# An earlier place for the products with the values in the latent attention loop

**Profiler page.** The page is one execution under the profiler, slowest core; times in us unless marked ns, Lnnn a source line. Parts: engine busy times, 40 slices in busy tenths (PEclk is TensorE's granted clock), DMA queues, the critical chain, the costliest instruction groups (busy, mean ns, idle before and its releaser), DMA issues.

```text
span 3458.3 us, 62176 instructions
## 1 busy us (share of the span) xinstructions
PE 2754.6 (80%) x20957; PEld 1884.8 (55%) x20957; DVE 2404.0 (70%) x6010; ACT 1648.5 (48%) x5709; POOL 762.7 (22%) x871
## 2 busy tenths in 40 slices
PE   3768888888888888858999999999999997588500
PEld 2435555555555555535666666666666665466400
DVE  3548878888878878836777777777777776555444
ACT  2336767666666666723333333333334332476400
POOL 0000000000000000012333333333333332466400
PEclk9869999999999999979999999999999998799855
DMA  7110000001000001024444445444444442455576
GB/s 195 35 31 23 27 25 25 25 27 34 27 25 25 25 26 35 18 85 131 146 151 150 148 145 153 145 150 148 137 150 151 146 145 86 137 173 171 168 232 216
DMA packets 251493, 353.57 MB, mean 102 GB/s; under 512 B 34791, under 2 KB 218258, under 8 KB 246826
## 3 DMA queue, kind: packets, MB, share of 16 engines
q1 hardware_dynamic: 220970, 289.80, 28.0%
q0 software_dynamic: 27072, 57.96, 5.4%
q10 hardware_dynamic: 3136, 1.84, 0.2%
HBM read 193.42 MB, written 160.25 MB: 102 GB/s over the span
## 4 chain that ended last, share of the span: by engine, by line
DMA 19%; PE 13%; DVE 11%; issue 6%; POOL 3%; SPq 2%; ACT 1%; DVEq 0%; POOLq 0%
PE wide L1845 7%; DMA arena<-h_rows 6%; DMA arena<-token_rows 3%; DMA expert_queries<-arena 3%; DMA token_rows<-arena 2%; DMA arena<-expert_queries,qidx 2%; POOL arena L770 2%; DMA arena<-routed_rows 2%; PE wide L1881 2%; DVE arena L1427 1%; DVE arena L1425 1%; DVE arena L1424 1%; DVE stA L1439 1%; DVE st L1475 1%; DVE resid L1484 1%
## 5 line engine op out<-in xcount | busy, mean ns | idle before, releaser
L867 ACT ACTIVATE arena<-arena 128x165 f32<-128x165 f32 x1536 | 646.0, 424 | 226.5 <-DVE arena L1232 226.5
L1226 DVE TENSOR_TENSOR arena<-wide,decay 128x990 f32<-128x990 f32 x256 | 302.5, 1182 | 182.1 <-PE wide L1696 181.1
L1845 PE MATMUL wide<-ow,arena 128*110 128x256 f32 x1536 | 350.4, 386 | 7.4 <-DVE arena L1427 6.0
L1845 PEld LDWEIGHTS wide<-ow,arena 128*110 128x110 f32 x1536 | 267.8, 178 | 78.4 <-DVE arena L1427 17.2
L720 POOL COPY arena<-arena 128x192 f32<-128x192 f32 x128 | 40.8, 348 | 1182.2 <-DVE arena L1248 1182.2
L1232 DVE TENSOR_REDUCE arena<-arena 128x6 f32<-128x990 f32 x256 | 299.9, 1172 | 0.1
L867 ACT ACTIVATION_READ_ACCUMULATOR arena<-arena 128x1 f32 x1536 | 290.7, 189 | 0.0
L1852 PE MATMUL bank_p<-qw,arena 128*110 128x512 f32 x384 | 196.9, 637 | 62.7 <-DVE arena L1326 62.7
L770 POOL DMA_INDIRECT arena<-expert_queries,qidx x192 | 201.3, 1049 | 191.4 <-DMA expert_queries<-arena 143.3
L1243 DVE COPY arena<-bank_h 128x384 f32<-128x384 f32 (+1 forms) x384 | 209.3, 545 | 1.8 <-PE bank_h L1716 0.9
L747 POOL DMA_INDIRECT routed_rows<-xnf,rows_u x192 | 192.2, 1001 | 61.9 <-issue 56.2
(11 more groups left out here) (259 smaller groups left out, 6173.8 us busy)
## 6 DMA issues: line engine op xcount, KB each, us to landing
expert_queries<-arena SPq DMA_DIRECT2D x96, 440.0 KB
masks<-onehot_rows SPq DMA_DIRECT2D x32, 1320.0 KB, 8.1
rel_span<-arena SPq DMA_DIRECT2D x64, 493.5 KB, 4.0
arena<-routed_rows SPq DMA_DIRECT2D x180, 128.5 KB, 2.3
arena<-h_rows SPq DMA_DIRECT2D x64, 330.0 KB
arena<-token_rows SPq DMA_DIRECT2D x64, 330.0 KB
h_rows<-arena SPq DMA_DIRECT2D x32, 330.0 KB
arena<-rel_span SPq DMA_DIRECT2D x128, 82.5 KB
```

The lines of the kernel that those rows point to most:

```text
L867: last = nc.scalar.activation(row, row, ACT.Exp, bias=lmax[:, place, 3 * (j % 2) + s:3 * (j % 2) + s + 1], scale=1.0, accum_out=sums[:, s, ...
L1226: nc.vector.tensor_tensor(lsc[:, place].rearrange("p s (h k) -> p h s k", h=2), both, same, ALU.mult).then_inc(ls_taken, 1)
L1845: i = mm(ACC[j // 2][0:TT, (j % 2) * D:(j % 2 + 1) * D], lhs(j), rhs, start=seq_start and j != 1, stop=last_, skip_group_check=True)
```

**Starting point.**

| what | value |
|---|---|
| median of 3 runs | 3451.23 us (3448.03 to 3464.27) |
| the profiled execution | 3460.05 us, span 3458.3 us |
| 100 to 1360 us of the trace: PE, DVE, ACT busy | 1054.17, 981.52, 808.72 of 1260.00 us |
| the same stretch: granted PE clock | 0.97 |
| 700 to 740 us, about one pair: PE, DVE, ACT busy | 34.53, 32.83, 27.21 of 40.00 us, clock 1.00 |

**Task.**

```python
def _L0_attn_ref(x, W_q, W_k, W_v, W_o, W_down_kv, W_up_k, W_up_v):
    q = x @ W_q
    latent_kv = (x @ W_k + x @ W_v) @ W_down_kv
    k_rec = split_heads(latent_kv @ W_up_k)
    v_rec = split_heads(latent_kv @ W_up_v)
    scores = jnp.einsum('bhqd,bhkd->bhqk', split_heads(q), k_rec) / math.sqrt(d)
    scores = scores * decay[None, None, :, :]
    attn = jax.nn.softmax(scores, axis=-1)
    out = jnp.einsum('bhqk,bhkd->bhqd', attn, v_rec)
    return join_heads(out) @ W_o
```

**Change tried.** The order of PE's program within a step is altered; no instruction is added, dropped or resized. In step 0 and 1 the products of the pair before's quads 2 and 3, and in step 3 those of this pair's quad 1, are issued ahead of transpose groups 2 and 3 (in step 0 behind the first divisors, in step 1 behind the first queries, in step 3 behind the last keys) instead of behind them. In step 2 the products of quad 0 stay where they were, behind group 4.

```diff
@@ latent_pair on the tensor engine
                     if t == 3 and ahead:
                         keys(n + 1, 3, lv_ready, n + 2)
+                    if t < 2 and before_:
+                        quad_values(n - 1, 1 - par, t + 2, k and k - 1)
+                    if t == 3 and now:
+                        quad_values(n, par, 1, k)
                     if turned:
                         quad_turn(n, t, 2, k)
                         quad_turn(n, t, 3, k)
...
                     if turned and t == 2:
                         quad_turn(n, t, 4, k)
-                    if t >= 2 and now:
-                        quad_values(n, par, t - 2, k)
-                    if t < 2 and before_:
-                        quad_values(n - 1, 1 - par, t + 2, k and k - 1)
+                    if t == 2 and now:
+                        quad_values(n, par, 0, k)
                     if turned:
                         if t != 2:
                             quad_turn(n, t, 4, k)
```

**Forecast.** The DVE chain of evictions, maxima and copies was taken to set the pace in most latent-loop steps, at full clock. Step 3's 39 us, step 1's 14 and step 0's near nothing sum to 53: 3451 + 53 = 3504 us, range 3475 to 3525.

**After the run.** Run time went up by 2.6%.

The changed kernel takes 3546.99 us (median of 4 runs, 3540.53 to 3556.87), beside 3457.36 us for the kernel before (median of 4): a ratio of 1.0264, 95% interval 1.0232 to 1.0297. It is slower, as forecast, but by about 90 us instead of 53, beyond the range.

The account below looks back on a forecast made before the run.

Parts of the forecast that it names:

- The direction: Whole kernel: slower 0.88, within 0.5% 0.07, faster by over 0.5% 0.05.
- DVE's masked copy by 1.26 us a pair: Step 3: remainder products come a product block later, so DVE stands about 1.26 us longer; 31 pairs give 39 us.
- The term for step 1: Step 1: DVE's copy of group 2 starts 1.0 us later, 0.55 us slack, 0.45 us remain; 14 us in all.
- Step 0: DVE reaches the copy of group 2 just about when the later group 2 ends: near nothing.
- the full granted clock of the kernel before: Latent loop: the granted clock is full where the DVE chain sets the pace; no time was forecast for a lower clock.
- The strongest way to the other side: Step 3: PE sets the end, the 0.66 us wait ahead of group 5 goes, 3431 us; faster by over 0.5% 0.05.

**Why the prediction had the direction right and the size wrong.**

The direction and the time lost to waits on DVE were right. It was forecast that the products, put ahead of groups 2 and 3 in step 3, would hold up the remainder products and so DVE's masked copy by 1.26 us a pair, 39 us in all. Where TensorE keeps its clock, step 3 grew from 12.02 to 13.23 us, 1.21 us a pair, 36 us over 30 pairs, and DVE's waits there for group 2 and the remainder products came to 0.50 and 0.78 us, 1.11 us more than before. The forecast had put all of it on the masked copy; 0.50 us came already at the copy of group 2 ahead of it.

The term for step 1 was right too: forecast at 0.45 us a pair, measured at 0.40 us (10.19 to 10.59 us), and 12.9 us for the whole loop with only steps 0 and 1 changed. Step 0 was forecast at nothing and kept its 7.55 us wherever the clock held.

The step that failed was to take the full granted clock of the kernel before for the changed one as well. The prediction itself had PE wait for DVE's copy ahead of the last transpose group of step 3 and saw that copy shift by the length of the product block, but counted this as time only. PE's wait ahead of the last transpose group of step 3 rose from 0.66 to 1.93 us, and in 21 of 29 pairs the clock was at its 1.2 GHz level in some part of the step: in one of them the output projection behind the wait took 3.02 us instead of 1.89 us, and with it DVE and the next scores came later. Of the 83.6 us by which 120 steps of the loop grew, 48.3 us are the longer steps at full clock, with the DVE waits, and 35.3 us are steps made longer still by the lower clock; about 8 us of these lie in step 1 of 5 pairs, and the rest in or behind step 3.

That this is the cause was shown by putting work into the wait: 12 transposes whose result nothing reads, 1.53 us of PE, ahead of that last group brought the granted clock in the loop from 0.95 back to 0.99, took 34.0 us from the 120 steps, and left 3511.18 us, a ratio of 1.0165 to the kernel before. The main cause of the outcome is thus twofold: products moved in front of transposes that DVE needs sooner (about 48 us), and TensorE's lower clock, which the PE wait that follows brings (about 35 us).

The two parts of the change are not additive. By the medians of whole runs the products moved in step 3 alone cost about 40 us, and those moved in steps 0 and 1 alone about 10 us, together about 50 us, near the forecast of 53; both at once cost about 90 us. With those of step 3 alone moved the same wait of 1.92 us is there, but TensorE was slow behind it in 3 of 29 pairs only. When step 1 of that kernel was made 0.44 us longer by added transposes, with its products left where they were, it was 13 of 29, and with 9 added transposes 17 of 29. So the early products of steps 0 and 1 are not needed for it; whether the length of a pair decides, or the work that PE has in it, these runs do not separate. In the trace of the changed kernel the slow pairs come in a regular order: from the 4th, 10th, 20th and 26th pair on, step 3 takes 15.9, 14.1, 14.1, 13.2 and 14.4 us in turn. What sets that order was not settled.

The Trainium skill, page "TensorE: Matmul & The Clock Gate", section "HAM oscillation — how this bites in real kernels", tells of a loop in which PE waits in every turn and starts the next stretch of matmuls at half rate. This trace agrees, with a granted clock of 0.50 behind the wait, but not in each turn: here it was 21 of 29. The section "What's actually happening" of the same page of the Trainium skill says that the chip watches PE's activity on a schedule that doesn't start with the kernel. That the share of slow pairs changes with the other work of the pair would fit that; no run here shows the schedule itself.

The strongest way to the other side, that PE and not DVE sets the end of step 3 and the product block fills a free place, did not occur: DVE waited for PE there in the changed kernel where it had hardly waited before.

**What to carry to other kernels.**

Before a block of independent matmuls is moved forward in a strict order, look at the engine that reads what now comes later. If it waits for that result already, nearly the whole block lands on its path (1.21 of 1.26 us in step 3); if it reaches the result without a wait, what lands is the block less the slack (0.40 us in step 1, nothing in step 0). The place that the block leaves can become a PE wait. Price that wait twice, as time and as a risk of the lower clock for what follows, and read the granted clock by stretches of a microsecond, as a mean over the loop of 0.95 hides 0.50. The costs of the parts of a change need not add up, so a change measured in halves can look cheaper (here 40 and 10 us) than it is whole (90 us).

**What the runs showed that was not expected.**

In or shortly behind a PE wait of 1.93 us TensorE fell to its 1.2 GHz level in this loop; in the kernel before, with waits of 0.66 us and 1.43 us in the same step, it fell behind neither in any of 29 pairs, and the mean in the loop was 1.00. The same wait of 1.92 to 1.93 us was followed by the lower clock in 3, 13, 17 or 21 of 29 pairs, depending on what else the pair held. And added matmuls that nothing reads, in an idle stretch of PE, made the changed kernel faster: 3511.18 us with them, 3546.99 us without.
